# Both transposes of a pair in the even step, a run of identity transposes at the start, and another order of the first products

## What was changed

Three things are changed. In the steady steps, the transposes of h of both graphs of a pair stand in the even step, in two banks, after the scores; the odd step has none. The makers of h (GpSimd), its statistics (VectorE) are one graph further ahead, and VectorE takes the two low parts between the second and the third group of scores of the even step. At the beginning, TensorE transposes the identity 20 times into a bank that nobody reads, until h of the first graph is there. Then all six q and k products of the first pair come first, with the transposes of graphs 2 and 3 among them, and the v products of graphs 0 and 1 last.

```diff
+WARMING = 20
-EVEN_USES = ["h_t", "qk0", "o", "qk1", "qk2", "v"]
-ODD_USES = ["av0", "av1", "h_t", "qk0", "o", "qk1", "qk2", "v"]
+EVEN_USES = ["h_t0", "h_t1", "qk0", "o", "qk1", "qk2", "v"]
+ODD_USES = ["av0", "av1", "qk0", "o", "qk1", "qk2", "v"]
-AHEAD = {"av0": -5, "av1": -4, "h_t": 4, "o": -5, "v": 2}
+AHEAD = {"av0": -5, "av1": -4, "h_t0": 4, "h_t1": 5, "o": -5, "v": 2}
...
 # GpSimd, step
+                if there(s + 7):
+                    scale_of_h(s + 7)
                 if there(s + 6):
-                    scale_of_h(s + 6)
-                if there(s + 5):
-                    make_h(s + 5)
-                if there(s + 6):
-                    root_of_h(s + 6)
+                    make_h(s + 6)
+                if there(s + 7):
+                    root_of_h(s + 7)
...
 # TensorE, step
-                if there(s + 4):
-                    transpose_h(s)
+                if s % 2 == 0 and there(s + 4):
+                    transpose_h(s + 4)
+                    transpose_h(s + 5)
...
 # TensorE, beginning
-            transpose_h(-4)
-            transpose_h(-3)
+            for _ in range(WARMING):
+                nc.tensor.transpose(ps_turn[BANKS - 1][:, 0:128], identity[:], identity[:])
+            transpose_h(0)
+            transpose_h(1)
             project_qk(-2, 0)
             project_qk(-2, 1)
-            transpose_h(-2)
             project_qk(-2, 2)
-            project_v(-2)
             project_qk(-1, 0)
-            transpose_h(-1)
+            transpose_h(2)
             project_qk(-1, 1)
             project_qk(-1, 2)
+            transpose_h(3)
+            project_v(-2)
             project_v(-1)
...
 # ScalarE, step
-                if there(s + 4):
-                    round_h(s)
+                if s % 2 == 0 and there(s + 4):
+                    round_h(s + 4)
+                    round_h(s + 5)
...
 # VectorE, step
                 if there(s):
-                    for j in range(quads):
-                        bias_scores(s, j)
-                if there(s + 4):
-                    rest_of_h(s)
+                    bias_scores(s, 0)
+                    bias_scores(s, 1)
+                if s % 2 == 0 and there(s + 4):
+                    rest_of_h(s + 4)
+                    rest_of_h(s + 5)
+                if there(s):
+                    bias_scores(s, 2)
+                    bias_scores(s, 3)
```

More of the change, by code:

```diff
@@ L192, in in_bank @@
         def in_bank(step, name):
-            if step < 0 and name == "h_t":
-                return ps_scores[step % quads]
             return ps_turn[turn(step, name) % BANKS]
@@ L220, in channels, with h_bank @@
             return slice(c * 128, (c + 1) * 128) if n in "qk" else slice(0, width)
+        def h_bank(graph):
+            if graph < 4:
+                return ps_scores[graph]
+            return in_bank(first_of(graph) - 4, f"h_t{graph % 2}")
         def av_bank(graph):
@@ L393, in _ @@
             root_of_h(4)
+            make_h(4)
+            scale_of_h(5)
+            root_of_h(5)
             for s in range(-1, graphs - 2):
@@ L409, in made @@
                 if name in AHEAD:
-                    return there(step + AHEAD[name]) and not (step < 0 and name == "h_t")
+                    return there(step + AHEAD[name]) and not (step < 0 and name in ("h_t0", "h_t1"))
                 return there(first_of(step) + PAIR)
@@ L424, in bank @@
                             pe.wait_ge(s_out, step + AHEAD[n] + 1)
-                        elif n == "h_t":
+                        elif n in ("h_t0", "h_t1"):
                             pe.wait_ge(s_h_lo, step + AHEAD[n] + 1)
@@ L446, in wait_for_weight, with transpose_h @@
                     pe.wait_ge(s_w_lo, weight_parts(n, c))
-            def transpose_h(s):
-                graph = s + AHEAD["h_t"]
-                ps = in_bank(s, "h_t") if s < 0 else bank(s, "h_t")
+            def transpose_h(graph):
+                ps = h_bank(graph)
+                if graph >= 4:
+                    bank(first_of(graph) - 4, f"h_t{graph % 2}")
                 pe.wait_ge(s_h, graph + 1)
@@ L658, in round_weight, with round_h @@
                                      scale=scale if n == "q" else 1.0).then_inc(s_w_hi, 1)
-            def round_h(s):
-                graph = s + AHEAD["h_t"]
+            def round_h(graph):
                 first = first_of(graph)
@@ L667, in round_h @@
                 nc.scalar.activation(h_hi[:, graph // PAIR % 2, :, graph % PAIR, :],
-                                     by_tile(in_bank(s, "h_t")), ACT.Relu).then_inc(s_h_hi, 1)
+                                     by_tile(h_bank(graph)), ACT.Relu).then_inc(s_h_hi, 1)
             def copy_qk(s, n):
@@ L797, in step @@
                     exponentials(s, (9, 10))
-            round_h(-4)
+            round_h(0)
             round_weight("q", 0)
-            round_h(-3)
+            round_h(1)
             round_weight("q", 1)
@@ L807, in _ @@
             copy_qk(-2, 0)
+            copy_qk(-2, 1)
             round_weight("v", 0)
-            copy_qk(-2, 1)
-            round_h(-2)
             copy_qk(-2, 2)
-            for s in range(-1, graphs - 2):
+            copy_qk(-1, 0)
+            round_h(2)
+            copy_qk(-1, 1)
+            copy_qk(-1, 2)
+            round_h(3)
+            copy_v(-1)
+            for s in range(graphs - 2):
                 step(s)
@@ L842, in mean, with rest_of_h @@
                 nc.vector.bn_aggr(mean_var[:, place, :], bn_parts[:, place, :]).then_inc(s_stats, 1)
-            def rest_of_h(s):
-                graph = s + AHEAD["h_t"]
+            def rest_of_h(graph):
                 of = (slice(None), graph // PAIR % 2, slice(None), graph % PAIR, slice(None))
@@ L848, in rest_of_h @@
                 nc.vector.scalar_tensor_tensor(
-                    out=h_lo[of], in0=by_tile(in_bank(s, "h_t")), scalar=0.0,
+                    out=h_lo[of], in0=by_tile(h_bank(graph)), scalar=0.0,
                     in1=h_hi[of].bitcast(F32), op0=ALU.max, op1=ALU.subtract).then_inc(s_h_lo, 1)
@@ L974, in step @@
                     invert(s - 1)
-                if there(s + 7):
-                    statistics(s + 7)
+                if there(s + 8):
+                    statistics(s + 8)
                 if there(s - 1):
                     factors(s - 1)
-                if there(s + 7):
-                    mean(s + 7)
+                if there(s + 8):
+                    mean(s + 8)
                 if s % 2 and there(s - 5):
@@ L1001, in _ @@
             first_statistics(1)
-            rest_of_h(-4)
+            rest_of_h(0)
             rest_of_weight("q", 0)
-            rest_of_h(-3)
+            rest_of_h(1)
             first_statistics(2)
@@ L1011, in _ @@
             rest_of_weight("v", 0)
-            rest_of_h(-2)
+            rest_of_h(2)
             first_statistics(4)
             first_statistics(5)
+            first_statistics(6)
+            rest_of_h(3)
             for s in range(-1, graphs - 2):
```

## The computation

```python
h = jnp.maximum(_layernorm(x, axis=-1), 0.0)
q = h @ Wq.T; k = h @ Wk.T; v = h @ Wv.T + bv       # split into 12 heads
a = einsum('bnhd,bmhd->bhnm', q, k) * 384 ** -0.5 + adj[:, None]
a = softmax(a, axis=-1)                              # rows that are all zero give zero
o = einsum('bhnm,bmhd->bnhd', a, v)
out = x + o @ Wo.T + bo
```

## Baseline

| what | value |
|---|---|
| median of the runs | 1115.23 us |
| the profiled execution, its own time | 1114.65 us |
| span of the profiled execution | 1112.8 us |
| TensorE busy | 1089.6 us, 98% |
| VectorE busy | 1055.8 us, 95% |
| ScalarE busy | 886.4 us, 80% |
| GpSimd busy | 826.5 us, 74% |
| share of TensorE in the chain that ended last | 93% |

### One profiled run, no edit

How to read it: one execution, slowest core, us unless ns; L and a number is a source line. 1 busy time by engine, 2 the same in 40 slices (tenths; PEclk the granted TensorE clock), 3 DMA queues, 4 the chain that set the end, 5 groups by cost and what they waited for, 6 DMA issues and landing times.

```text
span 1112.8 us, 37846 instructions
## 1 busy us (share of the span) xinstructions
PE 1089.6 (98%) x12324; PEld 1023.4 (92%) x12324; DVE 1055.8 (95%) x4235; ACT 886.4 (80%) x3858; POOL 826.5 (74%) x1159
## 2 busy tenths in 40 slices
PE   6799999999999999999999999999999999999997
PEld 5789999999999999999999999999999999999996
DVE  5899999999999999999999999999999999999986
ACT  4888888887887887888788788788888878878875
POOL 5677777877877877877877777777778778778753
DMA  6377787787787777777877877877877877877763
GB/s 189 108 233 236 231 266 233 233 269 224 242 263 221 253 252 228 257 248 226 261 240 231 264 230 234 264 232 232 269 226 237 264 228 244 261 229 241 238 200 132
DMA packets 147379, 260.56 MB, mean 234 GB/s; under 512 B 16240, under 2 KB 131184, under 8 KB 147184
## 3 DMA queue, kind: packets, MB, share of 16 engines
q1 hardware_dynamic: 129328, 160.62, 45.0%
q10 hardware_dynamic: 17856, 97.53, 28.5%
HBM read 134.61 MB, written 123.47 MB: 232 GB/s over the span
## 4 chain that ended last, share of the span: by engine, by line
PE 93%; ACT 3%; DVE 2%; issue 1%; POOL 1%; DMA 0%; ACTq 0%; POOLq 0%
PE ps_turn L440 70%; PE ps_scores L491 10%; PE ps_turn L501 8%; PE ps_turn L453 5%; ACT probs L703 2%; DVE scores L861 1%; ACT qk_t L676 0%; POOL h_rows L329 0%; PE ps_scores L532 0%; DMA x_in<-in_x 0%; PE ps_turn L609 0%; PE ps_scores L453 0%; PE ps_scores L440 0%; POOL rstd L322 0%; DVE probs L923 0%
## 5 line engine op out<-in xcount | busy, mean ns | idle before, releaser
L703 ACT ACTIVATE probs<-scores,minus_max 128x128 f32<-128x128 f32 x1536 | 597.8, 394 | 108.0 <-DVE minus_max L861 108.0
L345 POOL TENSOR_TENSOR probs<-probs,factor 128x512 f32<-128x512 f32 x381 | 385.9, 1041 | 263.0 <-DVE factor L894 263.0
L861 DVE CUSTOM_DVE_ANT_0 scores<-ps_scores,adj_in 128x128 f32<-128x128 f32 x1536 | 334.5, 286 | 3.5 <-PE ps_scores L491 2.9
L703 ACT ACTIVATION_READ_ACCUMULATOR probs<-scores,minus_max 128x1 f32 x1536 | 295.1, 192 | 0.0
L879 DVE STREAM_TRANSPOSE turned<-probs 128x1536 f32<-128x1536 f32 x125 | 221.8, 1774 | 0.4 <-POOL probs L345 0.4
L870 DVE TENSOR_REDUCE max_abs<-scores 128x12 f32<-128x1536 f32 x128 | 221.7, 1732 | 0.0
L440 PE MATMUL ps_turn<-h_hi,w_k_hi 128*128 128x256 f32 x576 | 167.5, 291 | 4.8 <-DVE h_lo L848 3.2
L440 PE MATMUL ps_turn<-h_hi,w_q_hi 128*128 128x256 f32 x576 | 167.2, 290 | 4.7 <-DVE h_lo L848 4.7
L440 PE MATMUL ps_turn<-h_hi,w_q_lo 128*128 128x256 f32 x576 | 162.5, 282 | 0.0
L440 PE MATMUL ps_turn<-h_lo,w_q_hi 128*128 128x256 f32 x576 | 162.3, 282 | 0.0
L440 PE MATMUL ps_turn<-h_lo,w_k_hi 128*128 128x256 f32 x576 | 161.8, 281 | 0.0
(11 more groups left out here) (84 smaller groups left out, 2370.0 us busy)
## 6 DMA issues: line engine op xcount, KB each, us to landing
aside<-turned SPq DMA_DIRECT2D x500, 192.0 KB, 4.9
attn_t<-aside ACTq DMA_DIRECT2D x124, 768.0 KB, 5.8
x_in<-in_x SPq DMA_DIRECT2D x128, 192.0 KB, 6.5
out_rows_dram<-out_rows SPq DMA_DIRECT2D x128, 192.0 KB, 4.3
adj_in<-in_adj SPq DMA_DIRECT2D x128, 64.0 KB, 5.2
attn_t<-aside SPq DMA_DIRECT2D x1, 768.0 KB, 5.4
w_q<-in_L_gnn_Wq SPq DMA_DIRECT2D x1, 576.0 KB, 5.3
w_k<-in_L_gnn_Wk SPq DMA_DIRECT2D x1, 576.0 KB, 6.5
```

Source lines behind the costliest of these rows:

```text
L345: nc.gpsimd.tensor_tensor(probs[:, b, of, :], probs[:, b, of, :], factor[:, b, of].unsqueeze(2).to_broadcast([128, quads, nodes]), ALU.mul ...
L703: last = nc.scalar.activation(probs[:, b, h, :], scores[:, b, h // quads, h % quads, :], ACT.Exp, scale=-1.0, bias=minus_max[:, b, h // qu ...
L861: last = nc.vector.tensor_tensor_reduce(out=scores[:, graph % 2, t, j, :], in0=ps_scores[j][:, t * nodes:(t + 1) * nodes], in1=adj_in[:, p ...
```

## A guess before measuring

The prediction took TensorE, busy for all 17.00 us of the steady window, to set the time. A steady gain of 4.3 us plus 2 us at the beginning made 6 us, so 1109 us, range 1103.5 to 1115.

## On the chip

Run time stayed within half a per cent, up by 0.14%.

The changed kernel takes 1116.74 us (median of 20 runs, 1115.52 to 1119.6) against 1115.22 us of the kernel before on the same chips (20 runs, 1113.96 to 1117.06). The ratio is 1.0014, with a 95% interval of 1.0008 to 1.0020: it is slower by about 1.5 us, a small loss, but a clear one. I had forecast 6 us less.

A forecast was written before the change was run, and what follows sets the result against it.

The forecast's parts named there:

- the steady gain of 0.07 us a pair: Steady steps on TensorE: six transposes in one run cost somewhat less than twice 0.30 us; 4.3 us over some 62 pairs.
- the 0.08 us stays: Odd step on TensorE: first product still followed after 0.20 us, neighbours after 0.12 us; this extra would not change.
- The one-off gain at the beginning: Beginning: with the identity run and v products last, the first scores come about 2 us earlier than 23.87 us.
- Since all later steps hang on the first scores, the end does too: From first scores to the end: the head start of about 2 us is kept, so the end comes earlier too.
- The way to the other side: Steady pairs: TensorE waits 0.1 to 0.2 us for ScalarE, VectorE or banks; about 1120 us; chance of slower 0.11.

## Afterwards

### Why the prediction was wrong

**The main cause of the measured outcome.** With both transposes in the even step a pair of steps takes 16.880 us on TensorE instead of 16.840 us, and TensorE has no gap there in either kernel. Over the 60 pairs behind the first attention product that is 2.1 us more (1012.20 against 1010.13 us), where the prediction had 4.3 us less: some 6.4 of the 7.5 us by which the outcome (1.5 us more) missed the forecast (6 us less). Up to that product the profiled execution of the change had lost another 0.78 us, behind the 60 pairs it lost nothing more. All six kernels with the pairing have a pair of 16.88 to 16.89 us; the kernel before and the new beginning with the old steps have 16.840 us. In the total, the new beginning with the old steps takes 1112.51 us, 0.9971 of the time before (0.9960 to 0.9981), where the whole change takes 1.0014 of it. With the pairing alone the kernel took 1116.31 us, a ratio of 1.0008 (0.9998 to 1.0018): a loss of 2 us just fits into that interval, but so does none, so that the length of the pair rests on the traces.

**The step that failed first: the steady gain of 0.07 us a pair, 4.3 us in all.** The prediction said that six transposes in one run should cost less than twice three, since the turn from the scores to transposes is paid once. That start of a run has a price, 0.056 us above the 0.109 us between neighbours. But the run's other end, which the prediction did not count, is cheap: the first product starts 0.028 us behind the last transpose, 0.081 us sooner than a neighbour would. Joining two runs saves one start and loses one end, so that six transposes hold 0.631 us where two runs of three held 0.604 us. The prediction divided a group's time by what it believed to be in it, without a row that showed a longer run to be cheaper. The Trainium skill, page "TensorE: Matmul & The Clock Gate", section "LDWEIGHTS (loading the stationary operand)", gives a weight load as its columns divided by 1.2 in ns, which for 128 columns is an estimate of 107 ns; each transpose here loads h of its own as weights, and the measured 109 ns between neighbours in a run agrees. That the load is what limits it was not tested.

**The second part of that step: the odd step "still turns from the scores to the products, so the 0.08 us stays".** This 0.08 us, by which the second product follows later than its neighbours do, grew. The first product right behind the scores is followed after 0.223 us, behind transposes after 0.202 us, with 0.12 us between neighbours. These 0.021 us and the 0.026 us of the transposes, less some 0.007 us in the products behind, are the 0.040 us of the pair.

**The one-off gain at the beginning, put at 2 us, was right in kind and largely lost on the way.** With the new beginning and the old steady steps the first scores came 1.44 us earlier and the kernel took about 3 us less. In the whole change they came only 0.64 us earlier (TensorE starts them at 22.15 instead of 22.79 us; the 23.87 us of the prediction is VectorE's first work on them). In the bank order of the paired steps the first k product takes the bank of the third q product and waits 0.74 us for ScalarE's copy, which the prediction didn't follow through the banks. With other banks for these products the first scores started at 21.30 us; the median was 0.9 us lower, which is within the noise. The identity run also gave less than it promised: the slow products at 9 to 12.6 us, which the prediction wanted to be rid of, stayed slow. Between the run and them TensorE waits 1.15 us and 1.17 us for h; that these waits are the reason was not tested.

**"Since all later steps hang on the first scores, the end does too"** holds only as far as the clock does. In the profiled execution of the change the granted clock fell to 0.50 twice between the first scores and the first attention product, and that product came 0.78 us later than before although the first scores had come 0.64 us earlier. With transposes of the identity in the waits of these steps the clock stayed at 1.00 and that product came at 62.24 us; yet the median of the times stayed at 1116.72 us, and that of the spans came down by only 0.45 us to 1114.5 us. So these dips are not the whole of the loss. The time does go with the clock, though: of the change's 20 executions, the six with a mean granted clock of 0.994 have a median of 1117.24 us, the six with 0.997 one of 1116.28 us, while the 51 executions of the kernel before that stand beside the experiments have 0.998 in 39 cases, with a median of about 1115.5 us. That is what goes together over the executions; that the clock makes the difference was not tested.

**The way to the other side was named wrongly.** It was a wait of TensorE for VectorE, ScalarE or the banks in each pair, worth 0.1 to 0.2 us. There is no such wait in the steady part; VectorE even had more room, 16.37 us busy in 17 against 16.58 us.

**What stays open.** Alone, the new beginning gained 3.0 us in the medians and the pairing lost 0.8 us; if these simply added up, the whole change would have gained about 2 us, but it lost 1.5 us. The 0.74 us wait and the dips of the clock are parts of this; how much each is worth in the median, the runs do not settle. With other banks and filled waits together the kernel still took 1116.84 us, not the 1112.5 us of the new beginning with the old steps plus the 2.1 us that the pairs explain. Of the 3.0 us of the new beginning alone the profiled executions show 1.3 us (spans of 1111.5 and 1112.8 us): 0.55 us up to the first attention product, nothing in the 60 pairs, and 0.8 us behind them. The remaining 1.6 us is the choice of the execution, 0.76 us above the median there and 0.8 us below it for the kernel before; the executions of a single kernel spread over 2.6 to 5.7 us. What sets the single executions apart I have not placed beyond the clock.

### What to carry to other kernels

Where an engine runs without gaps, its time is the sum of the distances between starts; moving equal pieces together saves only what a row shows as paid per group. Count both ends of the group, what it costs to begin it and what it costs or saves to leave it, and look for a longer run that is really cheaper before counting on it. Look also at what the moved piece stood between: taking it away creates a new neighbourhood, here scores next to products, with a price of its own. A head start at the beginning counts at the first point where the slowest engine becomes gapless, so follow it through the banks and the waits to there.

### What the runs showed of the hardware that I had not expected

- In a run of f32 transposes of 128x128 the second starts 0.165 us behind the first, the others 0.109 us apart, and a float32r product behind the run starts 0.028 us after the last transpose (means over some 50 pairs). From the last of the scores to whatever follows, transpose or product, it is 0.20 us.
- Behind twenty transposes of the identity, with nothing else on TensorE before, three transposes of h took 0.55 us, the figure of the steady steps, instead of the 0.88 us of the kernel before. After two waits of 1.15 and 1.17 us the products ran at the slow distance again (0.21 us between starts) until 12.6 us.
- The granted clock does not follow the waits alone. In the change it fell at 36.5 us, behind a wait of 1.81 us, and a wait of 1.53 us followed. In the kernel with other banks for the first products, waits of 1.82 and 1.78 us stood at the same places and TensorE was busy for only 0.22 us in the window from 36 to 38 us, and the clock stayed at 1.00 (window; busy us and count of TensorE, its weight loads, VectorE, ScalarE, GpSimd; granted clock, DMA share, GB/s):

```profile
34.00:36.00 2.00, 1.72 (x9) 1.52 (x9) 1.57 (x9) 2.00 (x11) 2.00 (x6) 1.00 0.00 0
36.00:38.00 2.00, 0.22 (x5) 0.10 (x4) 2.00 (x2) 2.00 (x11) 1.51 (x3) 1.00 0.10 23
38.00:40.00 2.00, 2.00 (x35) 1.88 (x36) 1.51 (x6) 2.00 (x9) 0.17 (x1) 1.00 0.95 195
```

- The profile of the kernel before holds no record of the clock: the page of that profile has no row for it. The 1.00 that its windows show from the start is therefore no reading: its products at 10 us lie 0.21 us apart, as slow ones do. There the distance of the starts told the pace, the column did not.
- A pair took 16.880 us in three profiled executions with the pairing and 16.893 us in three others, with TensorE busy throughout in all six. Nearly all of the 0.013 us, 0.8 us over 60 pairs, lies at one place: between the second and the third q product behind the six transposes, 0.115 us in the ones and 0.127 us in the others. Why was not found.
- In the two kernels with filled waits the time was 2.0 to 2.8 us longer than the span in 13 of 22 executions; in every execution of the others with a recorded span it was 1.75 to 1.88 us longer. Why was not found.
